# Router scores with the router as the stationary operand, in column tiles of TensorE

## The chip, the cores and the metric

The kernel runs on one core of a Trainium2 chip. What counts is the device time of one execution, in microseconds (us), the median of several runs.

## What is computed

Thirty-two sequences of 128 positions with 128 features pass four layers, each added to its input: a gated recurrence over the positions, a mixture of experts, a low-rank linear layer with gelu, and a mask. The change touches the mixture of experts (x is what the recurrence left, `t_emb` one vector of 128 for each sequence):

```python
router_in = concatenate([x_flat, t_flat], axis=-1)        # 256 features
s = sigmoid(router_in @ W_router.T)                       # 8 experts
_, topk_idx = top_k(s + router_bias, 2)
s_sel = take_along_axis(s, topk_idx, axis=1)
gates = where(denom > 1e-09, s_sel / (denom + 1e-09), 1 / 2)   # denom = sum of s_sel
routed_out += gelu(x_flat @ r_w1[e].T) @ r_w2[e].T * gates_full[:, e:e + 1]   # each expert e
out = (shared_out + routed_out) / 4
```

`t_flat` is the same for all positions of a sequence, so its half of the router gives one number for each sequence and expert: the conditional part. All eight experts are computed for all positions, and the gates are zero for those not chosen.

## The kernel before

Features lie on the partitions, positions on the columns. Four sequences make a group (`GB = 4`, `N = 512` columns), and there are eight groups. Every engine runs its own list of instructions, written out by hand, in order; semaphores tie them together. A group's recurrence, its shared experts, its eight routed experts and its linear layer overlap with those of the groups beside it.

TensorE's order is in `step(g)`: shared projections of group g with the linear layer of g-1 between them, `route(g + 1)` and the gate products of g+2 among the shared down products, then up and down products of the eight experts; before the last two down products the low-rank matmul and the first shared projection of g+1. The exact projections (`split_product`, L799 to L801) are three matmuls of reduced operands each, 512 columns; down products (L867, L899), gate products (L823) and the low-rank matmul (L833) are f32 matmuls of 512 columns, two records each.

The router (`route`, L869 to L876; the matmul is L874) takes for each of the four sequences the 128 columns of x1 as the stationary operand and moves the 8 columns of the router's first half. So positions come out on the partitions and (sequence, expert) on 32 columns of PSUM bank 6. VectorE adds the conditional part (`route_logits`, L476), ScalarE takes the sigmoid (`scores`, L274), and VectorE selects in 23 small instructions over 128x32 elements (`top_first` to `chosen_gates`, L507 to L545). `gates_out` (L551) turns the gates in 32x32 blocks, and SyncE's `spread_gates` (L192) stores the 16 KB to DRAM in 128 runs of 128 bytes and loads them back broadcast over all partitions, in four loads of two experts each. The gated products (`expert`, L566) multiply by them.

VectorE starts the selection of g+1 among the gated products of g: `route_logits`, `top_first` and `one_first`, then `candidates(g + 2)` (L469), which needs a gate product of TensorE; the rest is strung between the gated products, and `gates_out` comes after the sixth. Groups 0 and 1 have orders of their own (`first_step`, `second_start`). ScalarE takes the scores after splitting x1 and loading the sigmoid's table, ahead of the two sigmoids of the gates of g+2 (L244, L249).

The conditional part is computed once: VectorE forms all products of the condition and the router's second half in `cond_weight` (L611, 256 columns), TensorE sums them over the partitions with a matrix of ones (L947), VectorE copies the 256 columns to `route_cond` (L628).

Of the kernel before, what the change touches and what calls it, by code (L numbers as in the profile page):

```python
# [6 lines left out]
E = 8  # L7
SHARED = 2
GB = 4
# [16 lines left out]
COND, BIASES, ROUTER, ROUTE_BIAS, INDEX, RANK = 0, B, B + 4, B + 4 + 2 * E, B + 4 + 3 * E, B + 6 + 3 * E  # L26
# [6 lines left out]
def build(nc, xT, small_in, vT, uD, itok, gatesT, s1T, s3T, s2T, r1T, r2T, wlT, outT):  # L33
# [3 lines left out]
    gate_dram = nc.dram_tensor("gate_dram", [GROUPS, E, N], F32, kind="Internal").ap()  # L37

    with ExitStack() as ctx:
# [13 lines left out]
        wr_raw = small[:, ROUTER:ROUTER + 2 * E].rearrange("p (h e) -> p h e", h=2)  # L53
# [5 lines left out]
        cond_weight = sb("cond_weight", [128, B, E])  # L59
# [11 lines left out]
        route_cond = sb("route_cond", [128, B * E])  # L71
# [27 lines left out]
        logits = sb("logits", [128, GB * E])  # L99
        score = sb("score", [128, GB * E])  # L100
# [6 lines left out]
        gate_rows = sb("gate_rows", [128, GB * E])  # L107
        gate_T = sb("gate_T", [128, GB * E])
# [34 lines left out]
        pool_ready, pads_ready = sem("pool_ready"), sem("pads_ready")  # L143
# [15 lines left out]
        route_mm, logits_ready, score_ready = sem("route_mm"), sem("logits_ready"), sem("score_ready")  # L159
# [21 lines left out]
        def _(sp):  # L181
# [54 lines left out]
        def _(act):  # L236
# [128 lines left out]
        def _(pool):  # L365
            nc.gpsimd.memset(ones[:], 1.0).then_inc(pool_ready, 1)
            for p in range(2):
# [45 lines left out]
        def _(dve):  # L413
# [93 lines left out]
            def top_first(g):  # L507
                link = gate_link(g, 0)
                dve.wait_ge(score_ready, g + 1)
                if g >= 1:  # L510
                    dve.wait_ge(gates_T_ready, g)
# [28 lines left out]
            def chosen_gates(g):  # L540
                link = gate_link(g, 19)
                link(tt(t1["gain_valid"][:], t1["inv_denom"][:], t1["valid"][:], ALU.mult), wait=False)
# [51 lines left out]
            def link(ins):  # L594
# [16 lines left out]
            tt(cond_weight[:], cond.unsqueeze(2).to_broadcast([128, B, E]),  # L611
               wr_raw[:, 1, :].unsqueeze(1).to_broadcast([128, B, E]), ALU.mult).then_inc(keep_ready, 1)
# [15 lines left out]
            nc.vector.tensor_copy(route_cond[:], bank[2][:, 0:B * E]).then_inc(route_cond_ready, 1)  # L628
# [18 lines left out]
            dve.wait_ge(route_cond_ready, 1)  # L647
            route_logits(0)
# [11 lines left out]
            def mask_gain():  # L660
# [3 lines left out]
                dve.wait_ge(keep_ready, 3)  # L664
                assert setup[0] == SETUP_STEPS, setup

            def first_step():
                top_first(0)
# [28 lines left out]
            def second_start():  # L697
                route_logits(1)
# [39 lines left out]
            def experts(g):  # L738
                nxt = g + 1 < GROUPS
                if nxt:  # L740
                    route_logits(g + 1)
# [54 lines left out]
        def _(pe):  # L796
# [72 lines left out]
            def route(g):  # L869
                pe.wait_ge(x1_ready, g + 1)  # L870
                if g >= 1:
                    pe.wait_ge(logits_ready, g)
# [147 lines left out]
```

## Time and profile before

| | us |
|---|---|
| Three timed runs: median (lowest to highest) | 239.44 (237.87 to 239.65) |
| The profiled execution | 238.74 |
| its span, first to last instruction | 236.6 |
| TensorE matmuls busy | 228.2 (96%) |
| VectorE, ScalarE, GpSimd busy | 176.9, 144.6, 46.1 |

Shares of busy time are means over the whole span. The chain of work that ended last tells more: it goes back from the last instruction, at each step to what released it. In the rows of this document a line gives the start in us (in the chain and the timelines), the duration, the engine (PE is TensorE, PEld its weight loads, DVE VectorE, ACT ScalarE), the line of the kernel, what is written and read, and the shapes. The ends of matmuls are modelled.

### The profile page before, as it was taken

What the parts mean: (1) busy time and instruction counts of PE and PEld (TensorE: products, weight loads), DVE (VectorE), ACT (ScalarE), POOL (GpSimd) and SP (SyncE); (2) the same over time, 40 slices, a digit from 0 to 9 for tenths busy, and PEclk for the clock granted to TensorE, in tenths of its full rate; (3) what the DMA queues carried; (4) which work ended last, traced back from release to release, by engine and by line L of the source; (5) the groups of instructions that cost most, each with busy time, mean ns of one, the idle gap of its engine ahead of it and who ended that gap; (6) DMA issues with size and microseconds to landing.
All of it is one profiled execution on the core that took longest, in us unless ns stands there. A gap on an engine that the chain in (4) does not pass through costs nothing.

```text
span 236.6 us, 2802 instructions
## 1 busy us (share of the span) xinstructions
PE 228.2 (96%) x842; PEld 144.8 (61%) x842; DVE 176.9 (75%) x422; ACT 144.6 (61%) x244; POOL 46.1 (19%) x44
## 2 busy tenths in 40 slices
PE   8979998997999999999999999999999999999994
PEld 8476654574564766657565765657575767566752
DVE  3598898899978974979567975979667986933544
ACT  2684667662597467575776567584866568526641
POOL 2002043423220332024400442024400440000000
PEclk9999999999999999999999999999999999999998
DMA  6950055000280048001530039001650039003701
GB/s 210 359 204 3 1 169 216 0 1 3 53 304 1 0 118 314 0 0 57 212 161 3 0 99 330 2 0 56 184 195 0 0 94 332 6 0 110 293 35 55
DMA packets 10127, 24.74 MB, mean 105 GB/s; under 512 B 2432, under 2 KB 3456, under 8 KB 9984
## 3 DMA queue, kind: packets, MB, share of 16 engines
q1 hardware_dynamic: 9680, 24.32, 30.1%
q10 hardware_dynamic: 432, 0.25, 0.4%
q8 instruction: 6, 0.10, 0.2%
q14 instruction: 9, 0.07, 0.1%
HBM read 22.33 MB, written 2.23 MB: 104 GB/s over the span
## 4 chain that ended last, share of the span: by engine, by line
PE 72%; DVE 17%; issue 4%; ACT 3%; DMA 3%; DVEq 0%; POOL 0%; ACTq 0%; POOLq 0%
PE bank L899 19%; PE bank L799 10%; PE bank L801 10%; PE bank L800 10%; PE bank L867 9%; PE bank L823 5%; DVE h_gated L566 3%; PE bank L833 3%; PE bank L874 3%; PE bank L908 2%; PE bank L805 2%; DVE h_shared L556 2%; DMA gates<-gate_dram 2%; DVE forget_norm L418 2%; DVE scaled_cum L443 1%
## 5 line engine op out<-in xcount | busy, mean ns | idle before, releaser
L799 PE MATMUL bank<-x_hi,w_hi 128*128 128x512 f32 x128 | 69.7, 545 | 0.6 <-DVE h_shared L556 0.6
L899 PE MATMUL bank<-h_gated,w_down 128*128 128x512 f32 x128 | 62.4, 597 | 0.8 <-DVE h_gated L566 0.6
L566 DVE TENSOR_TENSOR h_gated<-bank,gates 128x512 f32<-128x512 f32 x64 | 42.8, 683 | 18.5 <-ACT bank L292 15.5
L292 ACT ACTIVATE bank<-bank 128x512 f32<-128x512 f32 x64 | 35.5, 592 | 27.8 <-PE bank L801 27.1
L801 PE MATMUL bank<-x_lo,w_hi 128*128 128x512 f32 x128 | 50.5, 394 | 0.0
L800 PE MATMUL bank<-x_hi,w_lo 128*128 128x512 f32 x128 | 50.4, 394 | 0.0
L238 ACT ACT_TABLE_LOAD x34 | 43.6, 1283 | 1.3 <-PEq L1012 0.7
L286 ACT ACTIVATE silu<-bank 128x512 f32<-128x512 f32 x32 | 19.1, 598 | 36.4 <-PE bank L801 31.3
L899 PEld LDWEIGHTS bank<-h_gated,w_down 128*128 128x128 f32 x128 | 23.6, 189 | 17.5 <-issue 9.6
L799 PEld LDWEIGHTS bank<-x_hi,w_hi 128*128 128x128 f32 x128 | 24.2, 189 | 16.4 <-issue 10.8
L800 PEld LDWEIGHTS bank<-x_hi,w_lo 128*128 128x128 f32 x128 | 24.2, 189 | 14.1 <-issue 11.0
L867 PE MATMUL bank<-h_shared,w_down 128*128 128x512 f32 x64 | 30.3, 596 | 0.6 <-DVE h_shared L556 0.6
L801 PEld LDWEIGHTS bank<-x_lo,w_hi 128*128 128x128 f32 x128 | 24.1, 188 | 5.6
L556 DVE SCALAR_TENSOR_TENSOR h_shared<-silu,bank 128x512 f32<-128x512 f32 x32 | 21.5, 671 | 3.7 <-ACT silu L286 3.4
L375 POOL TENSOR_TENSOR new_info<-inp_cand,inv_sum 128x512 f32<-128x512 f32 x7 | 10.0, 1433 | 68.9 <-ACT inv_sum L257 68.9
L823 PE MATMUL bank<-x_all,w_gate 128*128 128x512 f32 x48 | 23.0, 613 | 0.1
L867 PEld LDWEIGHTS bank<-h_shared,w_down 128*128 128x128 f32 x64 | 11.9, 190 | 12.2 <-issue 9.8
L823 PEld LDWEIGHTS bank<-x_all,w_gate 128*128 128x128 f32 x48 | 9.0, 198 | 9.4 <-issue 8.2
L400 POOL TENSOR_TENSOR gate_sum<-forget,inp 128x512 f32<-128x512 f32 x7 | 8.9, 1272 | 27.6 <-DVE x_lo L645 18.4
L443 DVE TENSOR_TENSOR_SCAN scaled_cum<-scan_mask,scaled 128x516 f32<-128x516 f32 x8 | 13.7, 1707 | 0.0
L393 POOL TENSOR_TENSOR x_lo<-x,x_hi 128x512 fp32r<-128x512 f32 x7 | 8.9, 1273 | 21.8 <-ACT x_hi L278 21.8
L805 PE MATMUL bank<-ones 128*128 128x128 f32 x70 | 10.8, 320 | 2.3 <-DVE log_cum L438 1.3
(102 smaller groups left out, 237.0 us busy)
## 6 DMA issues: line engine op xcount, KB each, us to landing
gates<-gate_dram SPq DMA_DIRECT2D x32, 512.0 KB, 5.8
out_T<-out_sb SPq DMA_DIRECT2D x7, 256.0 KB, 2.0
x_all<-in_xT SPq DMA_DIRECT2D x1, 1280.0 KB, 8.4
u_in<-in_uD SPq DMA_DIRECT2D x8, 128.0 KB, 3.1
x_all<-in_xT SPq DMA_DIRECT2D x3, 256.0 KB, 4.1
w_raw<-in_r1T SPq DMA_DIRECT2D x1, 512.0 KB, 4.8
w_down<-in_r2T SPq DMA_DIRECT2D x1, 512.0 KB, 5.8
w_raw<-in_s1T SPq DMA_DIRECT2D x1, 256.0 KB, 4.4
```

Of the source, the lines that this page charges most:

```text
L238: nc.scalar.preload_act_table_set(name)
L286: nc.scalar.activation(silu[s % 2][:], PAIRS[s][0][:], ACT.Silu).then_inc(silu_ready, 1)
L292: nc.scalar.activation(UP[e][:], UP[e][:], ACT.Gelu).then_inc(gelu_ready, 1)
L443: nc.vector.tensor_tensor_scan(scaled_cum[:], scan_mask[:], scaled[:], 0.0, ALU.mult, ALU.add)\
L556: nc.vector.scalar_tensor_tensor(h_shared[:, s, :], silu[s % 2][:], 1.0 / SHARED, PAIRS[s][1][:], ALU.mult, ALU.mult).then_inc(h_shared_re ...
L566: tt(h_gated[k % NH][:], UP[e][:], gates[g % 2][:, e * N:(e + 1) * N], ALU.mult).then_inc(h_gated_ready, 1)
L799: nc.tensor.matmul(out, w_hi[:, w, :], hi, start=True, stop=False)
L800: nc.tensor.matmul(out, w_lo[:, w, :], hi, start=False, stop=False)
L801: return nc.tensor.matmul(out, w_hi[:, w, :], lo, start=False, stop=True)
L823: nc.tensor.matmul(GATE_BANKS[n][:], w_gate[:, n, :], x_all[:, cols(g)], start=True, stop=True)\
L867: nc.tensor.matmul(ACC[:], w_down[:, s, :], h_shared[:, s, :], start=(s == 0), stop=False)
L899: nc.tensor.matmul(ACC[:], w_down[:, SU + e, :], h_gated[k % NH][:], start=False, stop=(e == E - 1))\
```

## The change

The router's weights are the stationary operand, padded from 8 to 32 columns, and the 128 positions of a sequence are the 128 moving columns. The four sequences use four tiles of 32 columns of the array (`tile_position`), and each writes its own 32 partitions of PSUM: partition 32b + e, column = position. The conditional part is computed with the same tiles from the second half of the router, as one column for each group, and enters as the bias of ScalarE's sigmoid, which works on 128x128 and waits for the router directly. VectorE turns the scores in 32x32 blocks, so that four blocks of positions stand where the four sequences stood; the selection reads and writes the first 8 of every 32 columns. The gates are written to a 128x128 tile zeroed at the start, turned back the same way, and stored with 128 runs of 512 bytes (64 KB, the padding too). The loads of the gates are the same.

```diff
-    gate_dram = nc.dram_tensor("gate_dram", [GROUPS, E, N], F32, kind="Internal").ap()
+    gate_dram = nc.dram_tensor("gate_dram", [GROUPS, TILE, N], F32, kind="Internal").ap()
...
-                sp.dma_start(gate_dram[g].rearrange("e (b k t) -> k (e b) t", b=GB, k=4), gate_T[:]).then_inc(gate_stored, 16)
+                sp.dma_start(gate_dram[g].rearrange("c (b t) -> b c t", b=GB), gate_T[:]).then_inc(gate_stored, 16)
...
             def scores(g):
-                act.wait_ge(logits_ready, g + 1)
-                nc.scalar.activation(score[:], logits[:], ACT.Sigmoid).then_inc(score_ready, 1)
+                act.wait_ge(route_mm, g + 1)
+                if g == 0:
+                    act.wait_ge(route_cond_ready, 1)
+                else:
+                    act.wait_ge(score_ready, g)
+                nc.scalar.activation(score_rows[:], ROUTE[:, 0:S], ACT.Sigmoid, bias=route_cond[:, g:g + 1])\
+                    .then_inc(score_rows_ready, 1)
...
-            def route_logits(g):
-                dve.wait_ge(route_mm, g + 1)
-                if g >= 1:
-                    dve.wait_ge(score_ready, g)
-                tt(logits[:], ROUTE[:, 0:GB * E], route_cond[:, g * GB * E:(g + 1) * GB * E], ALU.add)\
-                    .then_inc(logits_ready, 1)
-
-            sc = score[:].rearrange("p (b e) -> p b e", b=GB)
-            gate_out = gate_rows[:].rearrange("p (e b) -> p b e", b=GB)
+            def turn_scores(g):
+                dve.wait_ge(score_rows_ready, g + 1)
+                if g >= 1:
+                    dve.wait_ge(gates_T_ready, g)
+                nc.vector.transpose(score[:], score_rows[:]).then_inc(score_ready, 1)
+
+            sc = score[:].rearrange("p (k c) -> p k c", c=TILE)[:, :, 0:E]
+            gate_out = gate_cols[:].rearrange("p (k c) -> p k c", c=TILE)[:, :, 0:E]
...
-                nc.vector.transpose(gate_T[:], gate_rows[:]).then_inc(gates_T_ready, 1)
+                nc.vector.transpose(gate_T[:], gate_cols[:]).then_inc(gates_T_ready, 1)
...
-            tt(cond_weight[:], cond.unsqueeze(2).to_broadcast([128, B, E]),
-               wr_raw[:, 1, :].unsqueeze(1).to_broadcast([128, B, E]), ALU.mult).then_inc(keep_ready, 1)
...
-            nc.vector.tensor_copy(route_cond[:], bank[2][:, 0:B * E]).then_inc(route_cond_ready, 1)
+            nc.vector.tensor_copy(route_cond[:], bank[2][:, 0:GROUPS]).then_inc(route_cond_ready, 1)
...
             candidates(1)
-            dve.wait_ge(route_cond_ready, 1)
-            route_logits(0)
             effective(0)
...
             def first_step():
+                turn_scores(0)
                 top_first(0)
...
                 for j in range(GB):
-                    last = nc.tensor.matmul(ROUTE[:, j * E:(j + 1) * E], x1[g % 2][:, j * S:(j + 1) * S], wr_raw[:, 0, :],
-                                            start=True, stop=True)
+                    last = nc.tensor.matmul(ROUTE[j * TILE:(j + 1) * TILE, 0:S], router[:, 0, :], x1[g % 2][:, j * S:(j + 1) * S],
+                                            start=True, stop=True, tile_position=(0, j * TILE))
...
-            nc.tensor.matmul(bank[2][:, 0:B * E], ones[:], cond_weight[:].rearrange("p b e -> p (b e)"),
-                             start=True, stop=True).then_inc(cond_routed, 1)
+            for j in range(GB):
+                last = nc.tensor.matmul(bank[2][j * TILE:(j + 1) * TILE, 0:GROUPS], router[:, 1, :],
+                                        cond.rearrange("p (g b) -> p b g", b=GB)[:, j, :], start=True, stop=True,
+                                        tile_position=(0, j * TILE))
+            last.then_inc(cond_routed, 1)
```

`turn_scores(g + 1)` stands where `route_logits(g + 1)` stood in `second_start` and `experts`. The load of the small constants grows from 70 to 118 columns, since the router is padded.

## Rows read from the trace of the kernel before

**Rows 1.** The page's first part: busy time of the engines.
```profile
PE 228.2 (96%) x842; PEld 144.8 (61%) x842; DVE 176.9 (75%) x422; ACT 144.6 (61%) x244; POOL 46.1 (19%) x44
```

**Rows 2.** The chain that ended last: start, us, what.
```profile
19.34 1.06 PE bank L874 x8
...
44.61 0.81 PE bank L874 x8
...
61.00 1.97 DMA gate_dram<-gate_T
62.99 4.21 DMA gates<-gate_dram
...
86.68 0.79 PE bank L874 x8
...
107.94 0.89 PE bank L908 x8
...
113.33 0.87 PE bank L874 x8
...
122.09 0.86 PE bank L899 x2
...
193.53 0.85 PE bank L874 x8
```

**Rows 3.** Timeline of VectorE in a steady group; brackets: idle time before.
```profile
87.51 0.19 DVE L476 TENSOR_TENSOR logits<-bank,route_cond 128x32 f32<-128x32 f32 x1 [0.80 <-PE bank L874]
88.35 0.19 DVE L512 TENSOR_TENSOR biased<-score,small 128x32 f32<-128x32 f32 x1 [0.65 <-ACT score L274]
...
89.47 0.19 DVE L505 TENSOR_TENSOR one<-ranked,first 128x32 f32<-128x32 f32 x1
90.25 0.75 DVE L469 SCALAR_TENSOR_TENSOR inp_cand<-bank,small,inp 128x512 f32<-128x512 f32 x1 [0.59 <-PE bank L823]
93.22 0.69 DVE L566 TENSOR_TENSOR h_gated<-bank,gates 128x512 f32<-128x512 f32 x1 [2.21 <-ACT bank L292]
```

**Rows 4.** Groups of instructions by line and shape: busy us, mean ns, idle before.
```profile
L899 PE MATMUL bank<-h_gated,w_down 128*128 128x512 f32 x128 | 62.4, 597 | 0.8 <-DVE h_gated L566 0.6
...
L874 PE MATMUL bank<-small,x 128*128 128x8 f32 x64 | 8.0, 252 | 0.5 <-DVE x L457 0.5
L874 PEld LDWEIGHTS bank<-small,x 128*128 128x128 f32 x64 | 8.0, 191 | 4.6 <-DVE x L462 3.2 <-DVE x L457 0.7 <-issue 0.6
L299 ACT ACTIVATE bank<-bank,bias 128x128 f32<-128x128 f32 x28 | 7.8, 350 | 0.0
L908 PE MATMUL bank<-x,w_eff 128*128 128x128 f32 x56 | 7.5, 276 | 0.0
...
L274 ACT ACTIVATE score<-logits 128x32 f32<-128x32 f32 x8 | 1.8, 229 | 4.1 <-DVE logits L476 4.0
...
L551 DVE STREAM_TRANSPOSE gate_T<-gate_rows 128x32 f32<-128x32 f32 x8 | 1.6, 203 | 0.0
```

**Rows 5.** Timeline of TensorE's weight loads after a wait, in group 1.
```profile
54.78 0.19 PEld L799 LDWEIGHTS bank<-x_hi,w_hi 128*128 128x128 f32 x1 [1.07 <-DVE h_shared L556]
...
54.89 0.19 PEld L800 LDWEIGHTS bank<-x_hi,w_lo 128*128 128x128 f32 x1
```

**Rows 6.** Timeline of ScalarE in the same steady group as rows 3.
```profile
88.08 0.23 ACT L274 ACTIVATE score<-logits 128x32 f32<-128x32 f32 x1
88.47 0.69 ACT L244 ACTIVATE forget<-bank,small 128x512 f32<-128x512 f32 x1 [0.15 <-PE bank L823]
```

**Rows 7.** Timeline of VectorE in group 0.
```profile
23.66 0.69 DVE L556 SCALAR_TENSOR_TENSOR h_shared<-silu,bank 128x512 f32<-128x512 f32 x1 [0.35 <-ACT silu L286]
```

**Rows 8.** Timeline of VectorE: the first gated product of group 1.
```profile
67.27 0.69 DVE L566 TENSOR_TENSOR h_gated<-bank,gates 128x512 f32<-128x512 f32 x1 [1.01 <-DMA gates<-gate_dram]
```

**Rows 9.** The page's DMA issues: KB each, us from issue to landing.
```profile
out_T<-out_sb SPq DMA_DIRECT2D x7, 256.0 KB, 2.0
```

More of the change, by code:

```diff
@@ L24 @@
 X_CHUNKS = ((0, 1), (1, 2), (2, 3), (3, GROUPS))
-COND, BIASES, ROUTER, ROUTE_BIAS, INDEX, RANK = 0, B, B + 4, B + 4 + 2 * E, B + 4 + 3 * E, B + 6 + 3 * E
+TILE = 32
+COND, BIASES, ROUTER = 0, B, B + 4
+ROUTE_BIAS = ROUTER + 2 * TILE
+INDEX = ROUTE_BIAS + E
+RANK = INDEX + 2
 SMALL = RANK + E
@@ L52, in build @@
         small = sb("small", [128, SMALL])
-        wr_raw = small[:, ROUTER:ROUTER + 2 * E].rearrange("p (h e) -> p h e", h=2)
+        router = small[:, ROUTER:ROUTER + 2 * TILE].rearrange("p (h e) -> p h e", h=2)
         cond = small[:, COND:COND + B]
@@ L58, in build @@
         index = small[:, INDEX:INDEX + 2]
-        cond_weight = sb("cond_weight", [128, B, E])
         eps_col = sb("eps_col", [128, 1])
@@ L70, in build @@
         bias2 = sb("bias2", [128, B])
-        route_cond = sb("route_cond", [128, B * E])
+        route_cond = sb("route_cond", [128, GROUPS])
         x_all = sb("x_all", [128, B * S])
@@ L97, in build @@
         x1_lo = [sb(f"x1_lo{p}", [128, N], F32R) for p in range(2)]
-        logits = sb("logits", [128, GB * E])
-        score = sb("score", [128, GB * E])
+        score_rows = sb("score_rows", [128, S])
+        score = sb("score", [128, S])
         t8 = {n: sb(n, [128, GB, E]) for n in
@@ L106, in build @@
                "fallback")}
-        gate_rows = sb("gate_rows", [128, GB * E])
-        gate_T = sb("gate_T", [128, GB * E])
+        gate_cols = sb("gate_cols", [128, S])
+        gate_T = sb("gate_T", [128, S])
         gates = [sb(f"gates{p}", [128, E * N]) for p in range(2)]
@@ L141, in build @@
         out_stored = sem("out_stored")
-        pool_ready, pads_ready = sem("pool_ready"), sem("pads_ready")
+        pool_ready, pads_ready, padding_ready = sem("pool_ready"), sem("pads_ready"), sem("padding_ready")
         keep_ready, kept_counted = sem("keep_ready"), sem("kept_counted")
@@ L157, in build @@
         x1_ready, x1_hi_ready, x1_lo_ready = sem("x1_ready"), sem("x1_hi_ready"), sem("x1_lo_ready")
-        route_mm, logits_ready, score_ready = sem("route_mm"), sem("logits_ready"), sem("score_ready")
+        route_mm, score_rows_ready, score_ready = sem("route_mm"), sem("score_rows_ready"), sem("score_ready")
         gate_step, gates_T_ready = sem("gate_step"), sem("gates_T_ready")
@@ L366, in _ @@
             nc.gpsimd.memset(ones[:], 1.0).then_inc(pool_ready, 1)
+            nc.gpsimd.memset(gate_cols[:], 0.0).then_inc(padding_ready, 1)
             for p in range(2):
@@ L541, in chosen_gates @@
                 link = gate_link(g, 19)
+                if g == 0:
+                    dve.wait_ge(padding_ready, 1)
                 link(tt(t1["gain_valid"][:], t1["inv_denom"][:], t1["valid"][:], ALU.mult), wait=False)
@@ L663, in mask_gain @@
                 nc.vector.tensor_scalar(gain[:], gain[:], 1.0, None, ALU.add).then_inc(keep_ready, 1)
-                dve.wait_ge(keep_ready, 3)
+                dve.wait_ge(keep_ready, 2)
                 assert setup[0] == SETUP_STEPS, setup
             def first_step():
+                turn_scores(0)
                 top_first(0)
@@ L697, in second_start @@
             def second_start():
-                route_logits(1)
+                turn_scores(1)
                 top_first(1)
@@ L740, in experts @@
                 if nxt:
-                    route_logits(g + 1)
+                    turn_scores(g + 1)
                     top_first(g + 1)
@@ L944, in _ @@
             gates_pre(0)
-            pe.wait_ge(keep_ready, 2)
+            pe.wait_ge(keep_ready, 1)
             nc.tensor.matmul(bank[3][:, 0:B], ones[:], keep[:], start=True, stop=True).then_inc(kept_counted, 1)
-            nc.tensor.matmul(bank[2][:, 0:B * E], ones[:], cond_weight[:].rearrange("p b e -> p (b e)"),
-                             start=True, stop=True).then_inc(cond_routed, 1)
+            for j in range(GB):
[3 more added lines that the diff above has]
+            last.then_inc(cond_routed, 1)
             gates_pre(1)
@@ L991 @@
         diagonal[b, :, :, b, :] = sides[b]
+    padded_router = np.zeros((D, 2, TILE), f)
+    padded_router[:, :, :E] = np.asarray(L1_cond_W_router).reshape(E, 2, D).transpose(2, 1, 0)
     arrays = {
@@ L996 @@
             np.stack([np.asarray(a) for a in (L0_cond_b_f, L0_cond_b_i, L0_cond_b_h, L2_cond_fc_bias)], 1),
-            lay(np.asarray(L1_cond_W_router).reshape(E, 2, D), 2, 1, 0).reshape(D, 2 * E),
+            padded_router.reshape(D, 2 * TILE),
             np.broadcast_to(np.asarray(L1_cond_router_bias), (128, E)),
```

3 lines of the change are left out of this document (1 added, 2 removed).

## The prediction

> **What bounds the kernel now.** I read the page's first part, then the chain of work that ended last, the groups of instructions by line and shape, and the timelines of the first 86 us and of one steady group. TensorE is busy for 228.2 of 236.6 us, VectorE for 176.9 [rows 1]. The chain shows two regimes. From about 75 us on it is practically all TensorE: the router's matmuls of five groups start there between 86.68 and 193.53 us, (193.53 - 86.68)/4 = 26.7 us apart, with nothing but TensorE work on the chain in between [rows 2]. There, a nanosecond of TensorE time is a nanosecond of the span, and VectorE has idle time to spare: 0.80, 0.65, 0.59 and 2.21 us in the group from 84 to 111 us [rows 3]. Before 75 us the chain hops over the engines: the setup, the selection of the experts and the trip of the gates through DRAM lie on it, the latter with 1.97 us for the store and 4.21 us for the loads [rows 2].
>
> **The router's matmuls, which decide.** Today a group has four of them, each with 128 columns of x1 as the stationary operand and 8 moving columns. An f32 matmul is two records, each with a weight load; so eight loads and eight matmuls, x64 for the eight groups [rows 4]. On the chain the eight take 0.79 to 0.85 us in the first and the last of the steady groups, and 0.86 to 0.87 in the three between, of which one is shown [rows 2]; I go by 0.86, 108 ns each. The 8 moving columns can't be what takes that; the load of 128 columns is. The change swaps the operands: 32 columns are loaded and 128 are moved, four times, each into its own 32 columns of the array and its own 32 partitions of PSUM. The load nearly goes, the stream comes. What 128 moving columns cost is in the trace: the linear layer's four f32 matmuls of that size take 0.89 us on the chain, 111 ns a record [rows 2, 4]. So, one tile after another, the new form costs 8 x 0.111 = 0.89 us, against 0.86: the swap alone buys nothing. It pays only if the tiles run side by side. No row shows a tiled matmul, so I bound it. The two records of one matmul use the same 32 columns and must follow each other; if the second record of a tile runs beside the first of the next, 5 slots of 0.111 are left, 0.55 us; if all four tiles run beside each other, 2 slots, 0.22 us. One behind the other, 0.89.
>
> To this comes going into the tiled form and out of it, which no row shows either. It may cost nothing (the lower bound). A restart after a wait shows one weight load in front of its matmul: at 54.78 us a load starts, the next load at 54.89, 0.11 us later, and nothing is streaming beside the first [rows 5]. That is my middle value for each change of form. The upper one adds the tail of a matmul: an f32 matmul of 512 columns has 597 ns in its record [rows 4] while two of them are passed in 0.86 us, 430 ns each [rows 2], so 0.17 us are latency after the next could start; if the array has to empty, this shows, 0.28 us each way. The sum for a group: low 0.22 + 0 = 0.22; high 0.89 + 2 x 0.28 = 1.45. Between ends so far apart I take for the stream the middle of the 5-slot and the serial case, (0.55 + 0.89)/2 = 0.72, and 2 x 0.11 for the changes of form: 0.94 us, 0.08 more than now (bounds -0.64 and +0.59).
>
> The rule that speaks against the edit is in the Trainium skill, TensorEngine Tiling (Array Packing), section Tiling Modes: tiles work independently, but a change of the tiling mode, unlike one of the tile, drains the array. By that rule both changes of form cost their 0.28, and the sum for a group is 0.72 + 0.56 = 1.28 us; no row here shows it.
>
> How many groups count? Group 0's four lie on the chain at 19.34, between x1 and the low-rank matmul that precedes the first shared projection; group 1's at 44.61; groups 3 to 7 in the steady part; group 2's run while the gates' store and loads are on the chain, from 61.00 to 67.2 us [rows 2]. Seven times +0.08 is +0.6 us (bounds -4.5 and +4.1).
>
> **VectorE and ScalarE.** Removed: the sum of the logits, 0.19 us a group [rows 3], and a handoff (TensorE to VectorE to ScalarE to VectorE becomes TensorE to ScalarE to VectorE). Added: a transposition of 128x128 into the score, and the one of the gates grows from 128x32 (203 ns [rows 4]) to 128x128. Its growth I take from elementwise instructions: 128x32 takes 0.19 us [rows 3], 128x512 0.69 [rows 8], so 1.04 ns an element, and 96 columns more are 0.1 us: 0.30 us each. Bounds: none of the growth (0.20), and twice the rate, 0.40. The sigmoid grows from 229 ns to the 350 ns of a 128x128 activation on PSUM [rows 4]. All 23 selection steps keep 32 elements and their price. Net VectorE: -0.19 + 0.30 + 0.10 = +0.21 us a group.
>
> In a steady group this is hidden, and the rows of one such group show the cover [rows 3, 6]. The logits are there at 87.70, but the sigmoid starts at 88.08, after ScalarE's table load; it will start then in the new form too, since the router's matmuls, which start at 86.68, have ended before. It ends 0.12 us later, the transposition takes 0.30 and a handoff, so the selection starts at about 88.8 instead of 88.35 and reaches the candidates at 90.1 instead of 89.66: they wait for a matmul until 90.25 anyway. If the cover is gone, 2.21 us of idle time before the first gated product follow. The gates' turn is 0.1 us longer between the sixth and the seventh gated product, and TensorE reaches the seventh only after the low-rank matmul and the next shared projection (six matmuls). Queued behind the new wait of ScalarE (router and last scores instead of logits) are the two sigmoids of the next gates, the first of which starts at 88.47 today [rows 6]; the new one ends at 88.43.
>
> Before 75 us less is covered. Group 0: the turn now comes after the effective weights; the selection starts and ends 0.3 us later, and behind it stands the product at 23.66, which has 0.35 us of idle time in front of it in waiting for ScalarE [rows 7]; nothing. Its gates' turn pushes the queue on the chain by 0.1. In group 1 the score comes about 0.1 us later or equally late (and VectorE soon waits for ScalarE's inverse anyway), but the gates' turn leads directly to the store at 61.00, the four loads and the product that waits for them for 1.01 us [rows 2, 8]: +0.1. The store has 128 runs of 512 bytes in place of 128 of 128 bytes; it takes 1.97 us today for 16 KB [rows 2], and the result's stores take 2.0 us for 256 KB [rows 9], so the size hardly counts; I put the difference at 0 (bounds, one tenth and more of it: -0.3 and +0.3). The setup: the 256-wide product is gone from an idle VectorE; the copy of route_cond shrinks from 256 columns to 8, by 0.2 us, most of which the wait for the inverse behind it takes back; -0.1. The 256-wide f32 pair on TensorE becomes eight small records, where TensorE afterwards only runs to keep its clock until x1 is there: 0. The longer load of the small constants is needed first by ScalarE's first sigmoid, which waits for TensorE's first gate product anyway: 0. Sum of this part: +0.1 + 0.1 + 0.1 - 0.1 = +0.2 us, at most +0.8, at least -0.3.
>
> **The sum.** +0.6 + 0.2 = +0.8 us on the profiled execution, whose own time is 238.74 (span 236.6 and 2.1 around it): 239.5. The three timed runs have a median of 239.44, 0.7 above that execution, and reach from 237.87 to 239.65. On the median the sum would be 240.2. I take 239.7 us.
>
> **The rivals.**
> 1. *Side by side.* All four tiles overlap and the changes of form are hidden: 0.22 us a group, 7 x -0.64 + 0.2 = -4.3, so about 235.1 us. Halfway, 0.5 us a group, gives -2.5 + 0.2: 237.1. For it: the loads that limit the router today shrink to a quarter of the columns, and TensorE is the bound, so all of it reaches the end. Against it: the router's records, the shortest in the steady part, are 0.79/8 = 99 ns apart at best [rows 2], so a faster sequence of loads and matmuls is not seen. The skill's page TensorE: Matmul & The Clock Gate, Part 3, tells of three column tiles of 512 columns that ran 2.38 times as fast as singly; by that factor the stream would be 0.89/2.38 = 0.37 us (an estimate). Chance 0.17.
> 2. *The drain.* The tiles run one behind the other and each change of form empties the array: 1.45 us a group, +4.1 + 0.2, 243.0 us; slower by over 1% from 1.2 us a group on. For it: the next weight load, which lies under the previous matmul today, can't be taken ahead. Against it: the tail is latency, and part of it may stay hidden. Chance 0.17.
> 3. *The turns.* VectorE's transposition of 128 columns costs 0.6 us or more, and the extra lands in the first two groups, where VectorE is on the chain: +1.2 to +1.6 us, about 241. Against it: 203 ns for 32 columns is hardly above an ordinary instruction of that size. Chance 0.06.
> 4. *My forecast*, gain and change of form nearly cancel: 0.60; its own range is 238.0 to 241.0.
>
> **Numbers.** 1% is 2.4 us, about what can be told from no change. Faster by over 1% is rival 1: 0.17. Slower by over 1% is rival 2 and the tail of rival 3: 0.21. Same: 0.62. The range, with 2 in 10 outside, ends at half the side-by-side gain and at the start of the drain case: 237.0 to 242.2.
>
> **What would show it.** In the profile after, the router's eight records on the chain of a steady group: 0.94 us forecast, under 0.5 for rival 1, over 1.2 for rival 2; and the starts of matmuls of neighbouring tiles, 111 ns apart or less. A gap before the first tiled load and before the next untiled matmul gives the change of form. The period of a steady group should be 26.7 plus that difference; were it to move otherwise, my claim that all else is hidden is wrong. The transpositions should be near 0.3 us and the candidates still start on TensorE's release. I'm wrong as a whole if the period moves by over 0.3 us.

## The result: half a percent faster, where a small loss was forecast

| | median us (lowest to highest) | runs | ratio to before (95%) |
|---|---|---|---|
| Before | 239.33 (237.66 to 241.40) | 20 | |
| Changed | 237.74 (236.21 to 238.96) | 20 | 0.9948 (0.9929 to 0.9966) |

The ratio is 1.2 us of 239.3 (the medians are 1.6 apart), inside the 1% that the prediction called "same", but clear of noise and on the other side of it. The profiled execution has a span of 236.2 us, 0.4 less than the one before. Single profiles differ by up to 1.2 us in their first microseconds (the first candidates start between 8.2 and 9.4 us in the traces of this study, for kernels alike up to there), so from here on I compare intervals inside a trace. The change to the whole time goes by the timed runs.

Not all of that change lies in the span. For the timed runs beside the experiments the span of each is on record too. What is left around it is 1.82 to 2.00 us in the changed kernel and in every kernel made from it, with medians of 1.84 to 1.90. In the kernel before and the two made from that it is never under 2.07 us and up to 4.4, with medians of 2.14 to 2.20. So about 0.3 us of the difference of the medians (0.4 to 0.5 of the means) lies outside the span, where no trace shows what it is. Where the two kernels were timed on one chip, the median spans are 236.6 and 235.8 us.

The chain of work that ended last, of the changed kernel (start, us, what), with the lines that answer to [rows 2]:

```profile
44.46 0.40 PE bank L879 x8
...
60.68 2.52 DMA gate_dram<-gate_T
63.22 4.00 DMA gates<-gate_dram
...
86.72 0.36 PE bank L879 x8
...
113.12 0.36 PE bank L879 x8
113.47 2.77 PE bank L828 x6
116.24 1.72 PE bank L872 x4
...
137.81 1.72 PE bank L872 x4
...
190.27 2.68 DMA gate_dram<-gate_T
192.96 4.28 DMA gates<-gate_dram
```

The router's eight records (now L879) take 0.36 us of the chain instead of 0.86 or 0.87. But a group is not 0.50 us shorter: the router of two neighbouring groups starts at 86.72 and 113.12, 26.40 us apart against 26.7. And in group 6 the chain leaves TensorE and goes through the store and the loads of the gates, where the chain before stayed on TensorE.

The timeline of VectorE in the group of [rows 3], in the changed kernel, with the sum on GpSimd that runs at the same time:

```profile
88.51 0.31 DVE L485 STREAM_TRANSPOSE score<-score_rows 128x128 f32<-128x128 f32 x1 [1.78 <-ACT score_rows L281]
88.85 0.19 DVE L518 TENSOR_TENSOR biased<-score,small 128x32 f32<-128x32 f32 x1
...
89.97 1.18 DVE L513 TENSOR_TENSOR one<-ranked,first 128x32 f32<-128x32 f32 x1
91.19 0.75 DVE L478 SCALAR_TENSOR_TENSOR inp_cand<-bank,small,inp 128x512 f32<-128x512 f32 x1
92.92 0.69 DVE L574 TENSOR_TENSOR h_gated<-bank,gates 128x512 f32<-128x512 f32 x1 [0.98 <-ACT bank L300]
```

```profile
89.84 1.26 POOL L409 TENSOR_TENSOR gate_sum<-forget,inp 128x512 f32<-128x512 f32 x1 [1.70 <-ACT forget L247]
```

The same sum in the kernel before:

```profile
90.14 1.26 POOL L400 TENSOR_TENSOR gate_sum<-forget,inp 128x512 f32<-128x512 f32 x1 [2.03 <-ACT forget L244]
```

The turn takes 0.31 us and the selection starts at 88.85, both as forecast. Its sixth step, 0.19 us in [rows 3], takes 1.18: it came 0.5 us later than before and the sum 0.3 us earlier, and so the step fell into GpSimd's sum. The candidates start at 91.19 instead of 90.25, and 0.98 us of idle time are still left ahead of the first gated product. By the Trainium skill (SBUF — State Buffer, section SBUF: two separate sides) a GpSimd instruction that reads SBUF and a VectorE one with two SBUF inputs exclude each other for a whole instruction. This trace agrees: the sum started first, at 89.84, and ended at 91.10, and the step ended at 91.15.

The waits for the gates, from VectorE's timeline of the changed kernel, groups 1 and 6:

```profile
67.29 0.69 DVE L574 TENSOR_TENSOR h_gated<-bank,gates 128x512 f32<-128x512 f32 x1 [0.31 <-DMA gates<-gate_dram]
...
197.43 0.69 DVE L574 TENSOR_TENSOR h_gated<-bank,gates 128x512 f32<-128x512 f32 x1 [1.39 <-DMA gates<-gate_dram]
```

Putting the two traces beside each other gives the account. Each number is the changed kernel's time minus that of the kernel before, so negative means ahead, or gained.

| stretch | difference at its end, us | change within it |
|---|---|---|
| start to the shared down products of group 2 (84.8) | +0.05 | +0.05 |
| to those of group 6, four groups | -1.22 | -1.27 |
| group 6 (to 215) | -0.81 | +0.41 |
| group 7, to the last sum (L784) | -0.77 | +0.04 |
| the tail, to the store | -0.39 | +0.38 |

So the gain is 0.32 us in each steady group. The first two groups gain nothing, although their router is 0.5 us shorter too; group 6 gives something back, and so does the tail. Group 7's gated product waits for its gates too, 3.87 us by VectorE's timeline, but TensorE has other work until then: the stretch changes by 0.04. The experiments take these apart.

### The profile page after: what moved, and what is told of

Read it like the earlier page. It is cut to its first block, busy times and chain, and to the rows that moved or that the text cites. A ratio compares the mean times of both kernels' runs of the same rounds, so it can differ in the third digit from the quotient of the medians.

```text
span 236.2 us, 2814 instructions
## 1 busy us (share of the span) xinstructions
PE 226.4 (96%) x848; PEld 138.3 (59%) x848; DVE 182.8 (77%) x421; ACT 145.2 (61%) x244; POOL 46.0 (19%) x45
## 4 chain that ended last, share of the span: by engine, by line
PE 61%; DVE 22%; DMA 6%; issue 5%; ACT 4%; SPq 1%; DVEq 0%; POOL 0%; ACTq 0%; POOLq 0%
PE bank L904 17%; PE bank L804 8%; PE bank L806 8%; PE bank L805 8%; PE bank L872 7%; PE bank L828 6%; DVE h_gated L574 4%; DMA gates<-gate_dram 4%; DMA gate_dram<-gate_T 2%; DVE h_shared L564 2%; PE bank L838 2%; PE bank L810 2%; PE bank L913 2%; DVE forget_norm L427 2%; ACT L241 1%
## 5 line engine op out<-in xcount | busy, mean ns | idle before, releaser
L804 PE MATMUL bank<-x_hi,w_hi 128*128 128x512 f32 x128 | 69.9, 546 | 1.4 <-DVE inp_cand L478 0.8
L806 PE MATMUL bank<-x_lo,w_hi 128*128 128x512 f32 x128 | 50.7, 396 | 0.0
L805 PE MATMUL bank<-x_hi,w_lo 128*128 128x512 f32 x128 | 50.6, 395 | 0.0
L804 PEld LDWEIGHTS bank<-x_hi,w_hi 128*128 128x128 f32 x128 | 24.2, 189 | 17.5 <-issue 11.8
L805 PEld LDWEIGHTS bank<-x_hi,w_lo 128*128 128x128 f32 x128 | 24.2, 189 | 14.3 <-issue 11.0
L806 PEld LDWEIGHTS bank<-x_lo,w_hi 128*128 128x128 f32 x128 | 24.0, 188 | 5.8
```

The source lines that it names most:

```text
L804: nc.tensor.matmul(out, w_hi[:, w, :], hi, start=True, stop=False)
L805: nc.tensor.matmul(out, w_lo[:, w, :], hi, start=False, stop=False)
L806: return nc.tensor.matmul(out, w_hi[:, w, :], lo, start=False, stop=True)
```

## The experiments

**The tiles undone.** Is it the tiling or the swap of the operands? The router padded to 128 stationary columns, a zero matrix with the eight weights at column 32j, and the four matmuls summed into one result:

```diff
-                    last = nc.tensor.matmul(ROUTE[j * TILE:(j + 1) * TILE, 0:S], router[:, 0, :], x1[g % 2][:, j * S:(j + 1) * S],
-                                            start=True, stop=True, tile_position=(0, j * TILE))
+                    last = nc.tensor.matmul(ROUTE[:, 0:S], router_wide[:, j, :], x1[g % 2][:, j * S:(j + 1) * S],
+                                            start=(j == 0), stop=(j == GB - 1))
```

> The changed kernel, but the router without tiles: it is padded to 128 stationary columns with the 8 weights at column 32j, and the four matmuls of a group add up in one 128x128 result. Same result, same consumers, only the tiling undone. Theory A (the tiles run side by side): the router's eight records go back from 0.36 us on the chain to 0.86 to 0.89, no load gap behind them; the steady period goes from 26.4 to 26.8 us, the time is 1.5 to 3 us above the changed kernel's, so about 239.5 to 240.5, level with the kernel before or just above. Theory B (swapping the operands is what helped, the tiling is beside the point): the router stays under 0.5 us and the time at 237.7.

Measured: 239.05 us, 0.9998 (0.9965 to 1.0031) of before. The chain:

```profile
112.41 0.94 PE bank L885 x8
113.35 2.58 PE bank L832 x6
115.92 1.72 PE bank L876 x4
...
137.48 1.72 PE bank L876 x4
```

The router is back at 0.94, a little over the 0.86 to 0.89 expected, and the gain in the whole time is gone; the 239.05 us lie just under the expected range. Theory A holds: the tiling is what pays, the swap alone is worth nothing. By the spans it may even cost a little, though no more than noise: their mean is 237.2 us, against 236.9 for the kernel before on the same chip, and the shorter time around the span makes that up. One detail matters: the six gate products behind the router take 2.58 us here, 2.77 behind tiles. The stretch from the router's start to the end of the gate products is 3.51 us here and 3.12 (113.12 to 116.24) with tiles. So 0.58 are won on the router and 0.19 lost behind it.

**Four more matmuls, in four tiles and in one.** Both kernels add four f32 router matmuls a group that write where nobody reads. In the first they use the four tiles, in the second all the first tile:

```diff
                 for j in range(GB):
+                    nc.tensor.matmul(ROUTE[j * TILE:(j + 1) * TILE, S:2 * S], router[:, 0, :], x1[g % 2][:, j * S:(j + 1) * S],
+                                     start=True, stop=True, tile_position=(0, j * TILE))
+                for j in range(GB):
```

```diff
                 for j in range(GB):
+                    nc.tensor.matmul(ROUTE[0:TILE, S:2 * S], router[:, 0, :], x1[g % 2][:, j * S:(j + 1) * S],
+                                     start=True, stop=True, tile_position=(0, 0))
+                for j in range(GB):
```

> The changed kernel with four more tiled router matmuls a group, in the same four tiles, to columns of the bank that nobody reads: the price of eight more records without any change of form. Theory A (side by side, change of form small): 0.2 to 0.3 us more a group. Theory C (the tiled matmuls are nearly free and the change of form is most of the 0.36): under 0.15 us more. If the tiles ran one after another it would be 0.86 more, which the 0.36 already speaks against.

> As the run with four more tiled matmuls a group, but the four extra ones all use the first tile (columns 0 to 31), one after another. Theory A: they can't overlap, each record streams 128 columns in 0.107 us, so 0.86 us more a group and a record every 107 ns. Rival (a 32-column f32 matmul is simply cheap, overlap or not): the same 0.2 to 0.3 us as with four tiles.

Measured, one execution each: spans of 236.5 and 240.1 us. The chain with the four tiles used twice, from the router to the next down products:

```profile
113.24 0.36 PE bank L879 x8
...
113.81 2.77 PE bank L828 x6
116.58 1.72 PE bank L872 x4
```

And with the extra four in one tile:

```profile
114.29 0.88 PE bank L879 x7
...
115.50 2.77 PE bank L828 x6
118.27 1.72 PE bank L872 x4
```

From the router's start to the end of the gate products: 3.34 and 3.98 us, against 3.12. Four matmuls of 128 columns cost 0.22 us in four tiles and 0.86 us in one. The period of a steady group says the same, 26.61 and 27.25 us against 26.40. 0.22 is two slots of about 108 ns: in the changed kernel the first records of the four tiles start 7 ns apart, and the second ones follow as a block. 0.86 is eight such slots; in the trace the records in one tile start 109 ns apart. So tiling is worth a factor of 3.9, and a 32-column matmul is not cheap by itself. The weight loads show the same. In the first kernel 16 tiled loads pass in under 0.4 us; in the second the eight in one tile take most of a microsecond:

```profile
113.17 0.16 PEld L879 LDWEIGHTS bank<-x,small 128*32 128x32 f32 x8 [0.76 <-DVE x L471]
113.30 0.24 PEld L882 LDWEIGHTS bank<-x,small 128*32 128x32 f32 x8
```

```profile
114.22 0.79 PEld L879 LDWEIGHTS bank<-x,small 128*32 128x32 f32 x8 [0.76 <-DVE x L471]
114.90 0.33 PEld L882 LDWEIGHTS bank<-x,small 128*32 128x32 f32 x8
```

What is left is the change of form: 3.12 - 0.22 for the stream - 6 x 0.43 for the gate products = 0.32 us for both ways. 0.19 of it shows behind the router, the rest inside its 0.36. The same sum for the kernel without tiles, 3.51 - 0.86 - 2.58, leaves 0.07, so about 0.25 belongs to the tiles.

**A smaller store of the gates.** The first two groups gain nothing. The trace names the store: from its issue to the issue of the loads, 2.54 us instead of 1.99 in group 1 by SyncE's timeline.

```diff
-    gate_dram = nc.dram_tensor("gate_dram", [GROUPS, TILE, N], F32, kind="Internal").ap()
+    gate_dram = nc.dram_tensor("gate_dram", [GROUPS, E, N], F32, kind="Internal").ap()
...
-                sp.dma_start(gate_dram[g].rearrange("c (b t) -> b c t", b=GB), gate_T[:]).then_inc(gate_stored, 16)
+                sp.dma_start(gate_dram[g].rearrange("e (h b t) -> b (e h) t", h=4, b=GB), gate_T[:, 0:TILE]).then_inc(gate_stored, 16)
```

> The changed kernel with the store of the gates cut back to 128 runs of 128 bytes (16 KB) instead of 128 runs of 512 (64 KB): only the first 32 of the 128 columns of the turned gates are stored, and the loads, whose sizes and runs stay the same, read them; the gates of three quarters of the positions are left out and the rest is not in its place. Theory D (the larger store gave back what the router saved where the gates' trip is on the chain): the time from the store's issue to the loads' issue falls from 2.5 to 2.8 us to 2.0 to 2.3, group 1's first gated product comes up to 0.3 us earlier, the loss of 0.45 us in group 6 shrinks, and the whole is 0.4 to 0.8 us faster than the changed kernel (ratio to before about 0.992). Rival (the store costs the same, its place in the queue or the loads differ): store to loads stays at 2.5 or more and the time at 0.995.

Measured: 236.97 us, 0.9915 (0.9892 to 0.9938), 0.33% or 0.8 us under the changed kernel. SyncE's timeline in group 1:

```profile
60.64 0.58 SPq L197 DMA_DIRECT2D gate_dram<-gate_T  x1
62.62 1.75 SPq L203 DMA_DIRECT2D gates<-gate_dram  x4
```

1.98 us again; group 1's first gated product comes 0.43 us earlier than in the changed kernel, though the store was issued only 0.04 earlier. In group 6 the way from its first shared down product to the low-rank matmul falls from 15.49 to 14.74 us. Theory D stands: the four times larger store takes 0.5 us more. Of the 0.49 us that TensorE is ahead at group 1's low-rank matmul, 0.39 are now left at the shared down products of group 2, where the changed kernel has none. What the store costs in group 6 depends on the loads behind it and on when TensorE arrives. The first load landed between 3.4 and 5.3 us after its issue there, over all fourteen traces. The wait cost TensorE 0.75 and 0.77 us in the two profiles of the changed kernel and 1.3 and 1.9 us in two kernels further down (the addresses, the candidates). It cost nothing in the kernel without tiles, nor in the two with more matmuls, which come to group 6 later, all with the large store.

**The larger store in the kernel before.** The same cause, alone and the other way round. The gates are turned into the first 32 columns of a zeroed 128x128 tile, which is stored whole:

```diff
-    gate_dram = nc.dram_tensor("gate_dram", [GROUPS, E, N], F32, kind="Internal").ap()
+    gate_dram = nc.dram_tensor("gate_dram", [GROUPS, 32, N], F32, kind="Internal").ap()
...
-                sp.dma_start(gate_dram[g].rearrange("e (b k t) -> k (e b) t", b=GB, k=4), gate_T[:]).then_inc(gate_stored, 16)
+                sp.dma_start(gate_dram[g].rearrange("c (b t) -> b c t", b=GB), gate_T[:]).then_inc(gate_stored, 16)
```

> The kernel before with only the store of the gates enlarged, from 128 runs of 128 bytes to 128 runs of 512 (64 KB; the three added quarters are zeros, and the gates that are loaded are not in their places; the loads keep their size). Theory D: store to loads goes from 2.0 to 2.5 us, the first gated product of group 1 comes 0.5 us later, and the kernel is 0.4 to 0.6 us slower than before (ratio 1.002). Rival (the size is hidden where it counts): 1.000, first gated product of group 1 unmoved.

Measured: 1.0007 (0.9979 to 1.0036), which can't tell the two expectations apart. The trace can, SyncE's timeline in group 1:

```profile
60.23 0.57 SPq L194 DMA_DIRECT2D gate_dram<-gate_T  x1
62.69 1.28 SPq L200 DMA_DIRECT2D gates<-gate_dram  x3
```

2.46 us instead of 1.99. The first gated product of group 1 falls back by 0.42 us against the kernel before, and group 6 by another 0.4. So the price is there in either kernel; the timed runs neither confirm nor exclude it. For group 6 there is this one trace.

**The gates first in SyncE's list.** In group 6 the gates are late although they were ready early. The changed kernel turns them at 179.81 us and stores them at 190.27, because the result's store and two loads stand ahead in the list, and the result's store waits for ScalarE.

```diff
             for g in range(2, GROUPS):
+                spread_gates(g)
                 store(g - 2)
                 if g + 1 < GROUPS:
                     load_lowrank(g + 1)
-                spread_gates(g)
```

> The changed kernel with SyncE's order turned around from group 2 on: the gates of group g are stored and loaded before the result of g-2 is stored and the low-rank inputs of g+1 are loaded. Theory D (in group 6 the longer trip of the gates has eaten the slack because it waits in SyncE's list behind the result's store): the store is issued some 9 us earlier, no gated product from group 2 on waits for the gates, the offset to the kernel before no longer falls back by 0.45 us in group 6, and the ratio to before goes from 0.995 to about 0.993. Rival (the earlier loads collide with others and nothing is won): 0.995.

Measured: 237.05 us, 0.9914 (0.9879 to 0.9948). SyncE's timeline, group 6:

```profile
179.26 0.57 SPq L197 DMA_DIRECT2D gate_dram<-gate_T  x1
181.75 1.74 SPq L203 DMA_DIRECT2D gates<-gate_dram  x4
187.86 0.34 SPq L208 DMA_DIRECT2D out_T<-out_sb  x1
```

No gated product from group 2 on waits for the gates any more, and group 6 takes 14.74 us to the low-rank matmul instead of 15.49. Store to loads is 2.5 us in every group: now it is hidden. The same edit in the kernel before:

> The kernel before with the gates first in SyncE's list, nothing else. In its trace TensorE doesn't wait for the gates after group 1, group 6 having used up its slack but not more, so theory D says 0.999 to 1.000 of before: the new order is worth something only to the faster router. Rival (the order is a gain by itself, the router has no part in it): 0.996 or lower.

Measured: 0.9975 (0.9948 to 1.0002), between the two expectations. In its trace the distance to the kernel before stays between -0.88 and -0.94 us at the down products and low-rank matmuls of groups 1 to 7, so nothing was won or lost on the way. By the traces the order is worth something only once TensorE arrives at group 6 ahead of its gates, which a faster router or a larger store can bring about; the timed runs leave a gain of up to 0.5% open.

**The addresses.** Between the gate products and the next down products nothing was changed, and yet the stretch is 21.57 us in the changed kernel (116.24 to 137.81 on the chain) and 21.47 before. The matmuls of the split projections are 1.4 to 3 ns further apart than before: on average L806 starts 232.8 ns after L805 instead of 231.4, and L804 234.4 after L806 instead of 231.6 (starts after 80 us, pairs under 240 ns apart). The kernel without tiles has it too (232.6 and 234.6). What all have in common is where the tiles lie in SBUF: the large `cond_weight` is gone, `small` is larger.

```diff
+        space_a = sb("space_a", [128, 208])
         eps_col = sb("eps_col", [128, 1])
...
         route_cond = sb("route_cond", [128, GROUPS])
+        space_b = sb("space_b", [128, 248])
```

> The changed kernel with two unused tiles put into SBUF (208 and 248 columns), so that everything from the constants to x1's halves has the address it had before the change. In all traces of kernels made from the changed one, also the one without tiles, the matmuls of the split projections follow each other every 233 to 235 ns, against 231.5 before. Theory E (the places in SBUF do it): 231.5 again, the steady period falls from 26.40 to 26.32 us, the time by 0.5 to 0.8 us, ratio 0.992. Rival (it is what the other engines do beside them): 233 to 235 stays, ratio 0.995.

Measured: 237.29 us, 0.9929 (0.9901 to 0.9958). By time alone that is not told from 0.9948. The trace is clear. The rows of these instructions in the two kernels, the changed one and the one with the old addresses:

```profile
L806 PE MATMUL bank<-x_lo,w_hi 128*128 128x512 f32 x128 | 50.7, 396 | 0.0
L805 PE MATMUL bank<-x_hi,w_lo 128*128 128x512 f32 x128 | 50.6, 395 | 0.0
```

```profile
L808 PE MATMUL bank<-x_lo,w_hi 128*128 128x512 f32 x128 | 50.5, 394 | 0.0
L807 PE MATMUL bank<-x_hi,w_lo 128*128 128x512 f32 x128 | 50.4, 394 | 0.0
```

The spacings are 231.0 and 232.1 ns, the stretch is 21.48 us again, the period 26.33. Theory E holds for the stretch: 0.09 us a group from nothing but places in SBUF. It isn't the chip: of the kernels run on that chip, those with the new places have a period of 26.39 or 26.40. In the whole time little of it arrived here, because this kernel's gated product of group 6 waited 1.87 us for its gates, and TensorE's lead over the kernel before shrank by 0.90 us there. Which tile and which neighbour it is was not tried.

**The candidates before the collision.** VectorE's list in `experts`:

```diff
                     turn_scores(g + 1)
                     top_first(g + 1)
-                    one_first(g + 1)
                 if g + 2 < GROUPS:
                     candidates(g + 2)
+                if nxt:
+                    one_first(g + 1)
```

> The changed kernel with VectorE's candidates(g + 2) ahead of one_first(g + 1). In the changed kernel the last step of one_first takes 1.1 to 1.2 us instead of 0.19 in groups 1 to 3, while GpSimd adds the next two gates, and the candidates behind it start 0.8 to 0.9 us later than before. Theory F (that collision costs nothing but where TensorE waits for the candidates, 0.36 us in group 1): the candidates start on TensorE's release again, the collision moves or vanishes, TensorE's wait in group 1 goes, and the time falls by 0 to 0.3 us (ratio 0.994 to 0.995). Rival (the collision costs in every group): ratio 0.990 or lower.

Measured: 0.9958 (0.9926 to 0.9990), no gain. The candidates start 1.1 to 1.4 us earlier from group 1 on (90.11 instead of 91.19), but the first gated product of group 1 comes at 67.17 instead of 67.29, and this trace is 0.10 us ahead from its start; the product waits for ScalarE now. By the shared down products of group 2 the kernel is 0.16 us behind the changed one, and the steady period is the same, 26.39. In this profile group 6 waited 2.48 us for its gates, so the span is longer (237.1 us). The collision costs nothing that counts: theory F holds, without the gain of up to 0.3 us that it allowed.

**The changed kernel again, and the repairs together.** On one chip:

> The changed kernel once more, unaltered, beside the next three on the same chip: 0.995 of before; a second profile of it to see what repeats: router 0.36 us on the chain, period 26.40, store to loads 2.5 to 2.8 us, and whether group 6 waits for its gates again.

> The changed kernel with both repairs, the old addresses of x1's halves and the gates first in SyncE's list. If both causes are as the single runs say, they add up: 0.7 us from the addresses, 0.8 from the list, so 0.988 to 0.990 of before, period 26.33, no gated product from group 2 on waiting for the gates.

> The same with candidates ahead of one_first as well. The wait of TensorE in group 1 goes, but there the gates' DMA is next, so 0 to 0.3 us faster than the two repairs: 0.987 to 0.990.

| kernel | median us | to before, 95% |
|---|---|---|
| changed, again | 237.68 | 0.9942 (0.9907 to 0.9976) |
| old addresses and gates first | 236.12 | 0.9884 (0.9849 to 0.9920) |
| and candidates first | 236.31 | 0.9891 (0.9856 to 0.9926) |

The second profile of the changed kernel is 0.88 to 0.97 us ahead of the first at every group's down products and low-rank matmul, so its intervals are the same, group 6's wait (1.43 us) among them: it is no accident of one run. The two repairs add up as expected and beat both kernels: 1.2% under before, and 1.6 us under the changed kernel by the medians. With the candidates first on top there is nothing more to see, 0.2 us the other way, inside the noise; up to 0.3 us of gain had been expected.

## Why the prediction was wrong

*What bounds the kernel* was right: from group 2 on, what the router's stretch loses, the period loses, but for the 0.09 us explained by the addresses, as far as the gates arrive in time; in group 6 they don't.

*The stream of the tiles* is the step that failed first. The prediction had the right lower bound (two slots, 0.22 us) and the right serial one (0.89), and took the middle of the 5-slot and the serial case, 0.72. It took the overlap of neighbouring tiles to be partial or none. Measured: 0.22 in four tiles, which is full overlap, and 0.86 in one. There is no reason for the middle in the rows; what held it up was the argument that no sequence of loads and matmuls faster than 99 ns is seen. But the kernel before has no tiled matmul, so that could not be seen there. The factor 2.38 of the Trainium skill (TensorE: Matmul & The Clock Gate, Part 3), for three tiles of 512 columns, which the rival quoted and the sum did without, pointed the right way; with four tiles of 128 columns it is 3.9 here.

*The change of form* was 0.22 us and measured 0.32 for both ways, well under the 0.56 of an array that empties twice. The rule of the Trainium skill that a change of tiling mode drains the array (TensorEngine Tiling (Array Packing), Tiling Modes) agrees with these runs in so far as a change of form has a price, 0.32 us; whether it is a drain is not shown. The sum of 1.28 us that the prediction gave by it was too high by 0.50 in the stream and by 0.24 in the changes of form. Together: 0.94 forecast; measured 0.22 + 0.32 = 0.54 us a group. Against before the stretch with the gate products is 3.12 instead of 3.55 us (113.33 to 116.88 in the chain before), -0.43 instead of +0.08. By the prediction's own sign, a period moved by over 0.3 us, it was wrong as a whole: 26.40 against 26.73.

*Seven groups count* was wrong for one, and the store took another. In groups 0 and 1 TensorE is 0.53 and 0.49 us ahead at the low-rank matmul. Group 0's lead is down to 0.06 when group 1's router starts, after VectorE's list. Group 1's would have lasted: with the small store 0.39 us of it reach group 2, with the large one nothing. The chain before does show the router's records there; being on a chain is not the same as being the only thing that holds the next step.

*The store* was priced at 0 with bounds of 0.3, and costs 0.5 us. What failed there is the comparison with the result's stores, 256 KB landing in 2.0 us [rows 9]: it compares another interval (issue to landing) of another transfer (128 runs of 2 KB) with this one's issue to the next issue. What follows in group 6 was not seen at all. The prediction counted the cover for VectorE and not for the gates' loads, which a faster TensorE uses up.

*The turns and the selection* came out as said: 0.31 and 0.30 us for the two transpositions, 0.37 for the sigmoid, start of the selection at 88.85. The cover for the candidates failed by the collision with GpSimd, for which a slip of 0.5 us, and a sum 0.3 us earlier, were enough; the second cover named, the idle time before the first gated product, held.

Of the rivals, the first (side by side) had the right mechanism, with 237.1 us at half its gain, reckoned with 0.5 us a group. The measured 0.54 us a group is near that. That 237.74 is not far from 237.1 is in part luck: the tiles are wholly side by side, and the change of form, two early groups, the store, the addresses and the tail take back the larger part of the rest. (The rivals' times start from different bases, 235.1 and 237.1 us from the median of 239.44, 243.0 from the profiled 238.74; from the median it would be 243.7.) That 237.74 lies inside the forecast's range of 237.0 to 242.2 is no merit of the mechanism: the range reached down to half of this rival's gain. The prediction's sum with the measured terms, from group 2 on: -0.43 x 5 for the routers of groups 3 to 7, +0.09 x 6 for the addresses, +0.75 for group 6's gates (15.49 - 14.74), +0.38 for the tail, and +0.05 for all before it: -0.43 us. The two profiled spans show -0.4, the timed runs -1.2. Of these 0.8 us of difference, 0.3 to 0.5 us are the time around the span, which the prediction took as 2.1 us for both kernels; for the rest, about as large as what single executions of one kernel differ by, there is no cause on record.

*Open.* The last 0.38 us: in the changed kernel VectorE's last four instructions start after 0.28 us of idle time that nothing in the trace explains. Before, after, and with both repairs and the candidates first:

```profile
232.53 0.86 DVE L783 TENSOR_SCALAR x_gain<-x,gain 128x128 f32<-128x128 f32 x4
233.31 1.12 DVE L789 SCALAR_TENSOR_TENSOR x<-bank,gain,x_gain 128x128 f32<-128x128 f32 x4
```

```profile
231.77 0.86 DVE L788 TENSOR_SCALAR x_gain<-x,gain 128x128 f32<-128x128 f32 x4
232.91 1.13 DVE L794 SCALAR_TENSOR_TENSOR x<-bank,gain,x_gain 128x128 f32<-128x128 f32 x4 [0.28 <-issue]
```

```profile
230.70 0.86 DVE L791 TENSOR_SCALAR x_gain<-x,gain 128x128 f32<-128x128 f32 x4
231.48 1.12 DVE L797 SCALAR_TENSOR_TENSOR x<-bank,gain,x_gain 128x128 f32<-128x128 f32 x4
```

The gap, 0.26 to 0.28 us, is in all eight traces whose VectorE list is that of the changed kernel, also in those with the old addresses, the small store or the gates first. It is in none where that list differs: the kernel before and the two made from it, the kernel without tiles, and both with the candidates first. So it goes with the list and not with places in SBUF or the DMA queue; why is open.

## What to carry to other kernels

Where a small matmul is bound by the load of its big operand, make the small one stationary and spread the pieces over column tiles: four ran in the time of one here, for about 0.3 us a visit, so as an estimate from these numbers (three singly 0.65 us, in tiles 0.22 + 0.32) it pays from three such f32 matmuls a visit on. A gain on the busiest engine is only worth what the next one behind it leaves: look for the DMA whose slack the faster engine will use up, and move its issue ahead of anything in its queue that waits for something else. After an edit that moves tiles in SBUF, compare the spacing of matmuls that were not touched.

## What the runs showed of the hardware

- Four f32 matmuls of 128x32 by 128 columns: 0.22 us in four column tiles, 0.86 us in one tile, at the 2.4 GHz level (granted clock 0.997 and 1.0 in the two profiles). Going into the tiled form and out of it: 0.32 us together, of which 0.07 are left without tiles too.
- A store from SBUF to DRAM followed by a wait for it: 1.97 to 2.0 us for 128 runs of 128 bytes, 2.5 us for 128 runs of 512 bytes, undisturbed (the orders with the gates first); beside other transfers 2.0 to 2.6 and 2.5 to 3.0.
- Split-projection matmuls of 512 columns: 231 to 232 ns apart with one placement in SBUF, 233 to 235 with another, same instructions.
- The first of four loads of 512 KB from DRAM, issued one behind the other for group 6: landed after 3.4 to 5.3 us, over the fourteen traces.
- A VectorE instruction of 0.19 us with two SBUF inputs took 1.18 us beside a GpSimd sum that had started 0.13 us before it.
